# Another order of the stack images in DRAM, and an earlier place for the copies of the generated groups

### Which function is being tuned?

```python
q = split(x @ W_q.T); k = split(x @ W_k.T); v = split(x @ W_v.T)   # 16 heads of 16
attn = jax.nn.softmax(scale * jnp.einsum('bnqd,bnkd->bnqk', q, k), axis=-1)
o = jnp.einsum('bnqk,bnkd->bnqd', attn, v)
...
dWd = ((h_lang @ Wdd.T + bdd) * DELTA_SCALE).reshape(B, BN, D)
dWu = ((h_lang @ Wdu.T + bdu) * DELTA_SCALE).reshape(B, D, BN)
```

### What does the change do?

`d_im` had the part (three of them) as an outer dimension, with the rows of a head inside; now the three parts of a row lie next to each other, and a stack's row is 3 r + part instead of 16 part + r, in q and k alike. Stores and loads are written accordingly. In ScalarE's program the copy of a generated group stands one exponential earlier.

```diff
-        d_im = nc.dram_tensor("d_im", (2, 3, QUADS, 2, HD, 2, 2, CH), F32).ap()
+        d_im = nc.dram_tensor("d_im", (2, QUADS, 2, HD, 3, 2, 2, CH), F32).ap()
...
-                                    d_im[m // 2, g, quad:quad + 2, :, :, c % 2].rearrange(
+                                    d_im[m // 2, quad:quad + 2, :, :, g, c % 2].rearrange(
                                         "q t r p x -> (q t r) (p x)"),
...
-                        src = d_im[0, :, 0, t, :, c].rearrange("g r p x -> g r (p x)")
+                        src = d_im[0, 0, t, :, :, c].rearrange("r g p x -> (r g) (p x)")
...
-                        src = d_im[1, :, 0, t].rearrange("g r c p x -> g r (c p x)")
+                        src = d_im[1, 0, t].rearrange("r g c p x -> (r g) (c p x)")
...
-                            src = d_im[w, :, quad, t].rearrange("g r c p x -> g r (c p x)")
+                            src = d_im[w, quad, t].rearrange("r g c p x -> (r g) (c p x)")
...
-                            after_score[JH * (g + 1) + 3] = item[1]
+                            after_score[JH * (g + 1) + 2] = item[1]
```

### What does the profiler show before the change?

One profiled execution on the slowest core, in us unless ns is written; L12 is line 12 of the kernel. 1 busy time (PEld: TensorE's weight loads), 2 busy tenths in 40 slices (PEclk: granted clock), 3 DMA queues, 4 the chain that ended last, 5 costly groups with the idle time before them and its releaser, 6 DMA issues.

```text
span 904.4 us, 11050 instructions
## 1 busy us (share of the span) xinstructions
PE 739.4 (82%) x3918; PEld 422.2 (47%) x3918; DVE 561.8 (62%) x653; ACT 503.3 (56%) x850; POOL 146.9 (16%) x135
## 2 busy tenths in 40 slices
PE   7285099499696995988979998989999889887994
PEld 5263053133232331333323432767777667666772
DVE  4065067478476783876869942264675955878874
ACT  4252057367475673765757767344654574556552
POOL 4043050020200101100000273372022001100110
PEclk9788589889798896998999997899999999999998
DMA  5354436224333252143110420231000000000001
GB/s 203 113 166 153 158 141 183 83 75 109 113 94 110 78 136 89 61 118 110 50 52 10 113 57 15 55 99 47 1 1 0 1 1 1 23 1 1 24 1 46
DMA packets 42379, 65.40 MB, mean 72 GB/s; under 512 B 21998, under 2 KB 24302, under 8 KB 38702
## 3 DMA queue, kind: packets, MB, share of 16 engines
q1 hardware_dynamic: 42326, 64.71, 23.4%
HBM read 44.83 MB, written 19.53 MB: 71 GB/s over the span
## 4 chain that ended last, share of the span: by engine, by line
PE 61%; DMA 14%; DVE 12%; ACT 7%; issue 4%; SPq 2%; POOL 0%; ACTq 0%; DVEq 0%; POOLq 0%
PE ps L1705 12%; PE ps L1721 12%; PE ps L350 8%; PE ps L352 7%; PE ps L351 7%; PE ps L1660 6%; DMA q_st<-max_parts 6%; DMA d_im<-qk_sb 4%; DVE neg_max L1336 3%; DMA q_spare<-max_parts 2%; PE ps L1683 2%; DMA k_st<-d_im 2%; ACT probs L1068 1%; DVE std L1413 1%; PE ps L1806 1%
## 5 line engine op out<-in xcount | busy, mean ns | idle before, releaser
L1336 DVE TENSOR_REDUCE neg_max<-ps 128x1 f32<-128x1024 f32 x256 | 302.6, 1219 | 178.6 <-PE ps L1660 178.3
L1068 ACT ACTIVATE probs<-ps 128x512 f32<-128x512 f32 x512 | 267.7, 604 | 140.3 <-PE ps L1705 140.2
L1705 PE MATMUL ps<-q_st,k_st 50*128 50x512 f32 x384 | 149.1, 465 | 42.3 <-DMA q_st<-max_parts 35.8
L1721 PE MATMUL ps<-probs,v_aug 128*17 128x512 f32 x1024 | 143.3, 633 | 0.7 <-ACT probs L1068 0.7
L1660 PE MATMUL ps<-k_st,q_st 48*128 48x512 f32 x384 | 121.3, 451 | 27.4 <-DMA k_st<-d_im 19.7
L1705 PEld LDWEIGHTS ps<-q_st,k_st 50*128 50x128 f32 x384 | 67.0, 192 | 154.5 <-ACT probs L1068 99.5
L1660 PEld LDWEIGHTS ps<-k_st,q_st 48*128 48x128 f32 x384 | 55.8, 191 | 42.6 <-DMA k_st<-d_im 19.9
L350 PE MATMUL ps<-up_hi,n_hi 128*128 128x512 f32 x128 | 56.7, 443 | 4.0 <-DVE ht L1473 4.0
L1705 PE MATMUL ps<-q_spare,k_spare 50*128 50x512 f32 x128 | 49.6, 465 | 12.6 <-DMA q_spare<-max_parts 12.4
L350 PE MATMUL ps<-n_hi,ffn_hi 128*128 128x512 f32 x128 | 55.8, 436 | 0.8 <-issue 0.8
L351 PE MATMUL ps<-n_hi,ffn_lo 128*128 128x512 f32 x128 | 52.0, 406 | 0.0
(11 more groups left out here) (193 smaller groups left out, 1180.8 us busy)
## 6 DMA issues: line engine op xcount, KB each, us to landing
hyp_w<-in_hyp SPq DMA_DIRECT2D x16, 1024.0 KB, 5.8
d_im<-qk_sb SPq DMA_DIRECT2D x36, 256.0 KB, 3.2
k_st<-d_im SPq DMA_DIRECT2D x12, 384.0 KB
q_st<-d_im SPq DMA_DIRECT2D x10, 384.0 KB
d_im<-qk_more SPq DMA_DIRECT2D x12, 256.0 KB, 2.9
unit_raw<-in_ffn SPq DMA_DIRECT2D x8, 384.0 KB, 4.4
x_t<-in_x SPq DMA_DIRECT2D x4, 512.0 KB, 5.2
d_o<-av_sb SPq DMA_DIRECT2D x64, 32.0 KB
```

The lines of the kernel that those rows point to most:

```text
L1068: nc.scalar.activation(probs[:, score_slot(m)], ps[:, ST_BANK + m % 3, :], ACT.Exp, scale=SCALE).then_inc(exp_done, 1)
L1336: nc.vector.tensor_reduce(neg_max[:, u % 2, col:col + 1], ps[:, bank:bank + 2, :].rearrange("p h x -> p (h x)"), axis=AX.X, op=ALU.max, ne ...
L1705: nc.tensor.matmul(ps[:, ST_BANK + m % 3, :], k_st[slot][to, key:key + P], q_st[slot][to, at:at + CH], start=True, stop=True).then_inc(st_ ...
L1721: last = nc.tensor.matmul(ps[32 * j:32 * j + HD + 1, AV_BANK, :], v_aug[:, quad // NQ * KT + kt, quad % NQ * JH + j, :], probs[:, score_sl ...
```

### How long did it take before?

| what | before |
|---|---|
| time, median of 3 (lowest to highest) | 907.14 us (906.04 to 911.92) |
| the profiled execution: its own time, its span | 906.2 us, 904.4 us |
| busy share PE, VectorE, ScalarE, GpSimd | 82%, 62%, 56%, 16% |
| chain that ended last, share of PE, DMA, VectorE, ScalarE | 61%, 14%, 12%, 7% |
| mean granted TensorE clock | 0.911 of full speed |
| window 32.6 to 48.2 us: DMA share, rate, busy time of the four compute engines | 0.28, 98 GB/s, 0.00 us |
| window 57 to 79 us: DMA share, rate, busy time of PE | 0.61, 228 GB/s, 21.91 us |
| window 86.5 to 111.2 us: DMA share, rate, busy time of the four compute engines | 0.47, 174 GB/s, 0.00 us |
| one load of 384 KB in 128 rows (`condt`), issue to landing | 5.0 us |

### What was predicted before the run?

The prediction took the arrival of three-part stack loads on the one DMA queue, not an engine, as the bound. Early waits 32 us, units behind stack loads 60 and copies 5 made 97: 907 - 97 = 810 us, range 785 to 840.

### What happened to the run time?

The edit saved 11.1% of the run time.

| | before | after |
|---|---|---|
| time, median (lowest to highest), 4 executions each | 906.59 us (902.95 to 911.92) | 804.99 us (804.71 to 811.07) |
| the profiled execution: its own time, its span | 906.2 us, 904.4 us | 805.08 us, 803.3 us |
| chain that ended last, share of DMA | 14% | 3% |
| mean granted TensorE clock | 0.911 | 0.955 |

The ratio is 0.8891, with a 95% interval of 0.883 to 0.8952. Instructions, bytes and the busy time of VectorE and ScalarE are the same to within 0.3%. What went is waiting.

What follows compares the result with a forecast made beforehand.

Steps and rivals of the forecast that it cites:

- The three standstills of the first 120 us: Start of the kernel: waits of 8.12, 15.65 and 24.68 us, forecast to give back 4.5, 10.5 and 17 us.
- The wait for k: First 120 us: 15.65 us for two k loads, forecast to need about 5 us at 228 GB/s, 10.5 saved.
- The store behind four loads: First 120 us: a store issued behind four stack loads, its 24.68 us forecast to fall to about 8, 17 saved.
- The attention's units behind a stack load: Attention: six units lose about 10.7 us each to a stack load ahead of small maxima loads; 60 us come back.
- The early copies: Generated groups: TensorE waits 11.7 us for the 16 copies; half goes, 5 us saved.
- all of it lies on the path: Whole kernel: all 97 us of savings count toward the time, though overlap with other waits may eat some.
- The other side: Loads stay on as few engines, nothing returns, 16 copies of 0.6 us precede the exponential: 917 us; slower given 0.02.

### Why was the prediction right?

The main cause of the 101 us is that a stack load ran on few of the 16 DMA engines, because its source was written as three groups of 16 rows, and runs on all of them when it is one regular run of 48 rows. The share of the DMA engines that were busy while TensorE waited for the first k loads rose from 0.28 to 0.94, and in the kernel before it was 0.19, the work of 3 engines, in 6 us in which nearly all packets were rows of these loads. The regular run by itself, with the copies where they were, brought 86 us (816.3 us against 902.8 us in the same set of executions). Two more runs, both with the early copies, show that the grouping does it and not the order of the bytes in DRAM. With the new order in DRAM but the loads taken as three groups again, the kernel took 913.3 us, with a share of 0.27 in that wait. With the old order in DRAM and each load cut into three loads of 16 rows, it took 809.2 us. The change itself takes 805.0 us, and the kernel before took 901 to 907 us in the three sets of executions. The count of packets went with it each time: 442 more with the change, none more with three groups, 1,532 more with 102 loads of 16 rows in place of 34.

By the rule of the Trainium skill ("DMA: Bandwidth & Descriptors", on why a DMA increments its semaphore by 16), a load with three groups runs on 3 engines, and one of 48 or of 16 rows on 16, which would add 442 and 1,530 packets. The traces agree, with 442 and 1,532.

Point by point, with what the prediction had said:

- The three standstills of the first 120 us were to give back 32 us: 4.5 of the wait of 8.12 us behind the first two q loads, 10.5 of the 15.65 us for the first k loads, and 17 of the 24.68 us for a store behind four stack loads. They gave 28.2 us on the chain of waits (4.05, 9.14 and 15.05), and the second pair of maxima loads is issued 29.2 us earlier. All three terms were a little too big. The wait for k was to fall to about 5 us at 228 GB/s and fell to 6.51 us: 188 GB/s ran in it, and three stores of 256 KB were issued beside the loads, where the sum spoke of one. The store behind four loads was to wait about 8 us and waited 9.63 us: 243 GB/s ran in that time, which is 2.3 MB, more than the 1.8 MB that the sum comes to.
- The attention's units behind a stack load were to give back 60 us. With the new image order alone, the time between the second and the last pair of maxima loads fell by 60.1 us. The reading behind it held: TensorE had waited six times, 48.2 us in all, for a load of 8 KB that had been issued after a slow one of 1.5 MB, and these waits are gone. The forecast took the 60 us from the intervals between maxima loads, so it held more than waits: of the 60.1 us, 47.3 are idle time of TensorE and 12.8 its shorter busy time for the same matmuls, with a mean granted clock of 1.00 instead of 0.92. The prediction named the clock only as something that might come on top of its sum. With only these small loads moved to ScalarE's queue, TensorE's wait for them fell from 48.2 to 5.7 us too, but that kernel still took 896.7 us: TensorE waited 25.0 instead of 5.6 us for ScalarE's exponentials, and its matmuls between the same two loads took 13.9 us more.
- The early copies were to give 5 us, half of the 11.7 us that TensorE waited for them. This is the term that was mis-sized: with the new image order in place they gave 11 us by the medians (816.3 against 805.0 us, in different sets of executions), and 10.6 us in the traces' time between the maxima loads. The whole wait went, not half; ScalarE now waits for a generated group instead (6.9 us in all). With the old image order the same edit gave 5 us by the medians, which is not clear of noise (ratio 0.996, interval 0.9916 to 1.0004), and 8.2 us in the traces: TensorE's waits for the maxima grew from 48.2 to 51.9 us.
- That all of it lies on the path held: 29.2 us before the second pair of maxima loads, 70.7 us from there to the last pair and 1.2 us behind it make the whole difference of the spans.
- The other side, that the loads stay on as few engines and the copies then cost 10 us (917 us), did not come about. With the copies moved and the loads as before, the kernel took 897.8 us, no longer than without.

The forecast added up to 97 us, and the spans differ by 101.1 us: the early waits gave 2.8 us less than was thought, the units behind stack loads what was thought, the copies 5.6 us more, and 1.2 us lie behind the attention. So two small misses partly cancel; the large terms were right for the reason given, with the clock inside one of them.

### What carries over to other kernels?

A load whose DMA share is low while everything waits for it (0.28 here) is worth a look at its outermost dimension on both sides: a source in three groups of rows is the same bytes as one run of 48 rows, and here the difference was 86 us. The victim need not be the load itself: look for small loads and stores issued behind it that land late. Part of an edit's gain can go into such a wait and appear only when the wait is gone: with the old loads the copies made TensorE's waits for the maxima grow by 3.7 us, and they gave 8.2 us in the traces, against 10.6 us with the new loads. These are one execution each, so the size of the difference is not shown.

### What did the runs show of the hardware that was not expected?

Slow loads also slow the issue of later ones. The 32 stores of the inverted denominators are issued by SP behind the maxima loads; by line, with shortest, median and longest issue in ns, before:

```profile
L674 SPq DMA_DIRECT2D d_r<-den_inv x32: 315/496/6317, 225.6 to 583.4; - x32
...
DMA to landing us min/median/max: 1.8/5.1/12.1
```

and after:

```profile
L674 SPq DMA_DIRECT2D d_r<-den_inv x32: 315/488/1095, 179.0 to 484.1; - x32
...
DMA to landing us min/median/max: 1.7/1.9/2.8
```

The longest issue fell from 6.3 to 1.1 us, and the median landing from 5.1 to 1.9 us, though neither these stores nor their place in the program changed. The longest issue was 5.4 to 8.8 us in the other three runs that load three groups, and 1.2 and 2.0 us in the other two that do not.

The clock is part of the gain in the attention. In the kernel before, TensorE stood idle for 12.2 us until 181.0 us for the maxima. Its granted clock was 1.00 (2.4 GHz) ahead of that and 0.50 (1.2 GHz) just behind it, and eight matmuls of the same form took 1.05 us ahead of it and 1.91 us behind it:

```profile
167.35 1.05 PE L1721 MATMUL ps<-probs,v_aug 128*17 128x512 f32 x8
...
182.61 1.91 PE L1721 MATMUL ps<-probs,v_aug 128*17 128x512 f32 x8
```

```profile
181.00:183.00 2.00, 1.96 (x10) 1.04 (x14) 1.13 (x1) 1.10 (x4) 0.00 (x0) 0.50 0.05 16
```

It stood idle so six times between the second and the last pair of maxima loads. Over this stretch, before and after:

```profile
138.90:524.80 385.90, 324.80 (x1933) 125.40 (x1932) 271.32 (x271) 248.54 (x480) 29.95 (x40) 0.92 0.33 93
```

```profile
109.70:424.90 315.20, 314.11 (x1933) 127.32 (x1932) 270.40 (x271) 247.51 (x480) 30.22 (x40) 1.00 0.44 114
```

The mean clock rose from 0.92 to 1.00 of full speed, and the same 1933 matmuls were busy for 10.7 us less. The other 60.0 of the 70.7 us are idle time of TensorE, which fell from 61.1 to 1.1 us.
